# A drain of GpSimd's queue in the middle of a recurrent layer with sorted experts

**Profile.** The page is one execution under the profiler, slowest core; times in us unless marked ns, Lnnn a source line. Parts: engine busy times, 40 slices in busy tenths (PEclk is TensorE's granted clock), DMA queues, the critical chain, the costliest instruction groups (busy, mean ns, idle before and its releaser), DMA issues.

```text
span 352.3 us, 8417 instructions
## 1 busy us (share of the span) xinstructions
PE 317.5 (90%) x2372; PEld 271.6 (77%) x2372; DVE 290.2 (82%) x1070; ACT 251.2 (71%) x679; POOL 232.8 (66%) x266
## 2 busy tenths in 40 slices
PE   6699999888888899999999999999999999999900
PEld 2366666565464599899899999999999999999900
DVE  4799999998898988999988885557689889888840
ACT  1258899789759999986566779776767799667300
POOL 7051068767677887775777778777645467877880
PEclk9699999999999999999999999999999999999975
DMA  6992001001011313412322232322556321111110
GB/s 181 300 292 95 1 25 43 0 27 58 16 43 57 83 46 94 115 51 65 80 59 57 61 112 80 108 105 69 186 162 171 97 76 40 47 53 36 50 38 7
DMA packets 26636, 28.94 MB, mean 82 GB/s; under 512 B 4552, under 2 KB 22224, under 8 KB 26592
## 3 DMA queue, kind: packets, MB, share of 16 engines
q1 hardware_dynamic: 20336, 13.97, 14.8%
q0 software_dynamic: 6256, 14.43, 12.4%
HBM read 15.90 MB, written 12.49 MB: 81 GB/s over the span
## 4 chain that ended last, share of the span: by engine, by line
PE 53%; DVE 12%; POOL 8%; issue 6%; ACT 6%; DMA 1%; POOLq 0%; SPq 0%; ACTq 0%; DVEq 0%
PE ps_h L1482 26%; PE ps_u L1491 10%; PE ps_t L1491 7%; PE ps_p L1482 7%; POOL sorted_rows L1269 6%; DVE x_bn L1667 1%; DVE state L1797 1%; DVE u L1788 1%; PE ps_x L1446 1%; PE ps_q L1446 1%; ACT L1638 1%; DVE u L1780 1%; ACT xr L1577 1%; POOL out L1303 1%; ACT silu L1638 1%
## 5 line engine op out<-in xcount | busy, mean ns | idle before, releaser
L1482 PE MATMUL ps_h<-rows,w_up 128*128 128x128 f32 (+1 forms) x912 | 121.7, 277 | 0.5 <-issue 0.2
L1482 PEld LDWEIGHTS ps_h<-rows,w_up 128*128 128x128 f32 x912 | 110.8, 192 | 1.8 <-issue 0.9
L1625 ACT COPY w_up<-w_t 128x512 f32 x140 | 85.9, 619 | 20.2 <-PE ps_h L1482 14.3
L1269 POOL DMA_INDIRECT sorted_rows<-rows,slot_i x64 | 68.1, 1063 | 24.8 <-issue 21.0
L1638 ACT ACTIVATE silu<-ps_h 128x256 f32<-128x256 f32 x114 | 43.4, 384 | 25.2 <-PE ps_h L1482 24.7
L1491 PE MATMUL ps_u<-w_t,y 128*128 x352 | 55.9, 281 | 1.1 <-DVE xr L2407 0.8
L2370 DVE TENSOR_TENSOR y<-silu,ps_h 128x256 f32<-128x256 f32 x114 | 47.0, 415 | 5.3 <-ACT silu L1638 4.2
L1491 PEld LDWEIGHTS ps_u<-w_t,y 128*128 128x128 f32 x352 | 46.4, 191 | 3.3 <-issue 2.5
L1303 POOL DMA_INDIRECT out<-fin,xr x37 | 36.3, 980 | 17.7 <-DVE fin L2455 9.7
L1354 PE MATMUL ps_p<-x_norm_t,w_in_sb 128*128 128x512 f32 x72 | 39.1, 625 | 2.9 <-ACT tanh_a L1522 1.6
L1491 PE MATMUL ps_t<-w_t,y 128*128 x208 | 32.1, 277 | 1.7 <-DVE y L2370 1.7
(11 more groups left out here) (261 smaller groups left out, 642.0 us busy)
## 6 DMA issues: line engine op xcount, KB each, us to landing
rows<-in_L_attn_x SPq DMA_DIRECT2D x16, 256.0 KB, 5.1
late<-second_rows SPq DMA_DIRECT2D x27, 134.0 KB
xr<-sorted_rows SPq DMA_DIRECT2D x37, 70.0 KB
late<-in_L_ffn_w SPq DMA_DIRECT2D x1, 1024.0 KB, 13.6
sorted_rows<-rows,slot_i POOLq DMA_INDIRECT x64, 2.4
out<-fin,xr POOLq DMA_INDIRECT x37, 2.3
late<-sorted_rows,row_i POOLq DMA_INDIRECT x27, 2.5
second_rows<-late,move_i POOLq DMA_INDIRECT x27
```

The costliest lines, as they stand in the source:

```text
L1269: gp.indirect_dma_start(sorted_rows, bass.IndirectOffsetOnAxis(ap=slot_i[:, i:i + 1], axis=0), rows_i[:, i, :], None).then_inc(scattered[k ...
L1482: last = nc.tensor.matmul(to[:, j * P:(j + 1) * P], w_up[:, m % H_RING, j * P:(j + 1) * P], xt_flat[:, bass.ds(at, D)], start=True, stop=True)
L1625: nc.scalar.copy(w_up[:, m % H_RING, :], w_t[:, bass.ds(at, 2 * INTER)]).then_inc(w_up_ready, 1)
```

**Old kernel.**

| what | before |
|---|---|
| median of three runs | 353.82 us (353.19 to 356.59) |
| the profiled execution's own time | 354.08 us |
| its span | 352.3 us |
| TensorE busy | 317.5 us (90%) |
| VectorE busy | 290.2 us (82%) |
| ScalarE busy | 251.2 us (71%) |
| GpSimd busy | 232.8 us (66%) |
| granted TensorE clock, mean | 0.971 |

**Computes.**

```python
# attention part
x_norm = _rmsnorm(x, w_norm)
gate_a, gate_r, v = jnp.split(x_norm @ W_in, 3, axis=-1)
a, r, v = sigmoid(gate_a), sigmoid(gate_r), gelu(v)
u = (1.0 - a) * (r * v) * sigmoid(lambda_log)
h = a_t * h + u_t                      # a scan over time
x = _layernorm(x + (x + y @ W_out))
# experts
probs = softmax(x @ router_w.T)
topk_w, sel = top_k(probs, 2)
combine = (one_hot(sel, 8) * topk_w[..., None]).sum(axis=1)
h = einsum('td,eid->tei', x, w1)       # 8 experts, 2 * 256 rows each
y = h[..., 256:] * silu(h[..., :256])
ffn = einsum('tei,ehi,te->th', y, w2, combine)
out = _layernorm(x + ffn)
```

**Patch.** Behind the sixteenth scatter of output rows (`b == 15`, `FIN_RING` is 8), GpSimd executes one drain. Nothing else differs: the work, its order on every engine and its semaphores stay.

```diff
@@ -1302,6 +1302,9 @@
                 gp_once.wait_ge(fin_ready, b + 1)
                 gp.indirect_dma_start(out_rows, bass.IndirectOffsetOnAxis(ap=token_of(b), axis=0),
                                       fin[:, b % FIN_RING, :], None).then_inc(out_stored[b % FIN_RING], 16)
+                if b == 2 * FIN_RING - 1:
+
+                    gp.drain()
```

**After the run.** The kernel now needs 1.5% less time.

With the drain on the way the kernel takes 350.38 us in the median of 20 runs, against 354.99 us of the kernel before in 20 runs of the same kind: ratio 0.9852, 95% interval 0.9827 to 0.9877. It is 1.5% faster, by 4.6 us in the medians. The profiled execution took 349.81 us, with a span of 348.1 us.

A forecast was written before the change was run, and what follows sets the result against it. The prediction took the chain to run through TensorE until 333.6 us, then VectorE and GpSimd's last scatters; with the early drain hidden in gaps, the end loses 4.0 us: 353.8 - 4.0 = 349.8 us, between 347.5 and 354.1.

The forecast's parts named there:

- The place of the gain: Behind GpSimd's last scatter: the 8.8 us from 343.47 us to the span's end at 352.3 us is what the change can move.
- The size of the gain at the end: At the program's end: 134 of 182 transfers drained early, at 0.03 us each, take 4.0 us off.
- 2 us of the tail as fixed: Of some 7.5 us behind the last scatter's landing, 2 us stay and 5.5 us go to 182 transfers.
- the forecast's own line: For a drain: 0.03 us for each indirect transfer issued since the last drain, beside the fixed 2 us.
- The price on the way: Behind the sixteenth output scatter: the early drain costs 4.0 us and up to 2 us of waiting for that scatter.
- The forecast of where it would go: Behind the sixteenth output scatter: the early drain fills GpSimd's 4.36 us gap and spills into those of 1.82 and 4.11 us.
- A tail that is fixed, whatever was drained before: Main rival, at the end: the early drain hides in its gap, time stays near 353.7 us; within 1% had chance 0.43.
- The slower side: Early drain takes 17.7 us, overruns 10.3 us of gaps by 7.4 us, scatters never catch up: 361 us; slower, chance 0.05.

**Why the prediction was nearly right, and by which wrong step.**

**The main cause.** The drain at the end of the program is shorter when fewer indirect transfers were issued since GpSimd's last drain: its own time, from the end of GpSimd's last issue to the end of the drain, fell from 8.65 us, with 182 transfers before it, to 3.98 us, with 48, which is 4.67 us, and the medians fell by 4.6 us. With 16 transfers it took 1.97 us, with 89, 7.33 us. That it is the queue, and not that some drain had gone before, was shown by a drain placed behind only eight transfers: the end stayed at 8.64 us. Nor is it the time since the last drain: 104 transfers issued over 159 us took 8.56 us, 64 in the first 163 us of the program 5.30 us. That the price on the way costs nothing here was shown by the trace: GpSimd stood still for 9.15 us behind the sixteenth output scatter, the next eight scatters closed up, and the root behind them was no later than its engine had been before the drain (0.40 us). Where the gap was missing, with the drain behind the forty-eighth output scatter, the end fell to 1.97 us and the kernel took 0.8% longer, as VectorE waited 8.66 us for the root behind the drain.

**The place of the gain** was forecast rightly: what could shrink was the stretch from the last issue to the end of the span, by the part of the drain that goes with what is in the queue. It shrank from 8.8 to 4.2 us. TensorE's work was untouched (317.7 us busy against 317.5).

**The size of the gain at the end** was forecast as 4.0 us and measured as 4.67 us, but by a wrong law. The step that failed was to take 2 us of the tail as fixed and spread the other 5.5 us evenly over all 182 transfers, 0.03 us each. An output scatter costs the drain 0.063 us (the difference between 48 and 16 of them, 2.01 us over 32), and the cost has a ceiling: with 118, 174 and 182 transfers behind the last drain on the way, the end took 8.64, 8.64 and 8.65 us. The gain is not the price of the 134 transfers that were drained early; it is the ceiling less the price of the 48 that were left. Half the price per transfer, and no ceiling: that the two errors nearly cancelled was luck. The 2 us taken as fixed behind the landing of the last scatter were too much as well: with 16 transfers left, its data had landed 2.2 us after the start of its issue at 352.73 us, and the span ended at 355.9 us, 0.9 us later. By the forecast's own line a drain ahead of the last 118 transfers should have saved some 2 us at the end; it saved nothing (8.64 us).

**The price on the way** was forecast as 4.0 us and up to 2 us of waiting, and was 8.40 us: the drain on the way costs about as much as the one at the end did (8.65 us). What 134 transfers cost is therefore more than what the end gives back. The forecast of where it would go held: GpSimd's gaps of 4.36, 1.82 and 4.11 us behind the sixteenth output scatter took it, and of the last 0.90 us are left.

**The rivals of the prediction.** A tail that is fixed, whatever was drained before, is out: the ends measured run from 1.97 to 8.65 us. The slower side, a drain that overruns the gaps, did not come about at this place with 8.40 us against 10.3 us of gaps, but it is real: it is what happened behind the forty-eighth scatter, with 9.06 us on the way, the last scatter 10.2 us later and the end 6.7 us shorter. The way there was another than the forecast's, in which only scatters fall behind: VectorE waited 8.66 us for the root that GpSimd computes behind the drain, and TensorE for VectorE, so that TensorE was busy for 4.33 of the 7 us from 318 us on, where it had been busy throughout.

**What stays open.** Why there is a ceiling: the runs show where it lies, between 104 and 118 transfers, not what makes it. In DMA packets, of which a scatter or gather makes 32 and a transfer that puts rows back 48, that is between 3,760 and 4,208. The Trainium skill, page "DMA: Bandwidth & Descriptors", section "SWDGE vs HWDGE vs iDMA", says that GpSimd's descriptors are appended to rings in a part of SBUF set aside for them; a ring of limited length could make such a ceiling, but no run here shows one. That packets and not transfers set the price is a fit: the line through the ends with 16 and 48 transfers (0.97 us and 1.96 ns a packet) gives 7.4 and 8.3 us for 89 and 104, measured as 7.33 and 8.56 us. Nor is it shown why drains on the way lie off this line, to both sides (5.30 us for 64 scatters, where the line gives 5.0; 5.78 us for 27 gathers, 27 transfers that put back and 16 scatters, where it gives 6.2), or why 166 transfers took 9.06 us there and 134 took 8.40, about the ceiling of 8.65 us. The times of the kernels with a drain ahead of the gathers or earlier say little about the drain: in the profile of the one with the drain behind the last scatter of sorted rows TensorE's granted clock was 0.93 from 100 to 150 us, against 1.00 before, and that is ahead of its drain. With drains there and behind the sixteenth output scatter it was 0.57 from 100 to 112 us, and the last scatter of sorted rows was 3.64 us later than in the change before any drain; so why this kernel gained less (0.8% in place of 1.5%) stays open.

**What to carry to other kernels.**

Where GpSimd issues many indirect transfers, look at what lies between its last issue and the end of the span, and read the drain's line there in the trace. A drain in a gap of GpSimd late in the program, with few transfers left behind it, moves most of that time off the end; what counts is how few are left, not how many were drained, and above the ceiling an earlier drain buys nothing. It needs a gap, or several in a row, as long as the drain itself (8.4 us here); where GpSimd has no gap, and an engine waits for what it computes next, more is lost than the end gives back (0.8% longer behind the forty-eighth scatter).

**What the hardware showed that was not expected.**

- The time of the drain at the end stops growing: 8.65 us for 182 transfers, 8.64 us for 118, 8.56 us for 104, and 7.33, 3.98 and 1.97 us for 89, 48 and 16. It is not the moving of data: before the change the last scatter's data had landed 2.2 us after the start of its issue at 342.50 us, and the drain ended at 352.1 us.
- Below the ceiling it fits packets better than transfers: about 2 ns each, so that a transfer that puts back rows (48 packets) weighs half as much again as a scatter of output (32). Two ends, with 89 and 104 transfers, bear this out.
- A drain on the way with eight transfers before it still took 2.66 us. Most of that passed before the eighth had landed, at 60.3 us (3.3 us after the start of its issue at 57.02 us); the drain ended at 60.7 us. The Trainium skill, page "Perfetto Trace Analysis", section "DMA Instruction — SWDGE (GPSIMD)", says that the profile ends such an instruction when its descriptors are written, not when its data has moved; the trace agrees: a scatter of output has 0.97 us of issue and 2.3 us from the start of that issue to landing.
- The idle time behind the sixteenth scatter was put down to VectorE, 9.15 us, though the drain caused it; the drain's own line has to be read beside it.
